# Bounds of four count blocks in one load, the lay ahead of the keep, and two-bit counts read as fp16 in a graph network kernel

## The diff under test

In the count loop VectorE and TensorE load the bounds of all four blocks of a group at its head, and no longer within the second block; ScalarE lays two blocks before it keeps one, in place of after. In the relation sums the conversion is gone: the words of 0 to 3 are read as fp16, in which the integer n stands for n times 2^-24, and the sums are scaled by 2^24 in the factor that divides by the count.

```diff
+WHOLE = 2.0 ** 24
...
         def spans(eng, w):
-            bounds = ((0, T), (FIX + 1, T + FIX + 1), (NT - T, NT + WC * (T + FIX + 1)), (0, 1)) * 2
-            found = load_row(eng, k.cnt_row[:, ds(w, 2), :].rearrange("a w c -> a (w c)"), bounds)
-            return found[0:3], found[4:7]
+            bounds = ((0, T), (FIX + 1, T + FIX + 1), (NT - T, NT + WC * (T + FIX + 1)), (0, 1)) * SETS
+            found = load_row(eng, k.cnt_row[:, ds(w, SETS), :].rearrange("a w c -> a (w c)"), bounds)
+            return [found[4 * u:4 * u + 3] for u in range(SETS)]
...
                 following = spans(v, w)          # and the same on TensorE
                 for u in range(SETS):
-                    first, end, place = following[u % 2]
+                    first, end, place = following[u]
...
-                    if u == 1:
-                        following = spans(v, w + 2)
                     for s in range(1, STEPS):
                         fixed(w, u, s)
...
                 for u in range(PER):
-                    keep(w, u)
                     if u % 2 == 0:
                         lay_two(w, u + 2)
+                    keep(w, u)
...
# relation_sums
-        count = [b[:, :, :].bitcast(BF16) for b in bits]
+        count = [b[:, :, :].bitcast(F16) for b in bits]
...
-            def number(w, r):
-                wait_alone(v, cut, w * NREL + (r + 1 + 2 * NREL), passed[0])
-                v.tensor_copy(count[r], bits[r][:, :, :]).then_inc(made_v, 1)
...
-                    own.do(v.tensor_scalar(over[:, :], sums[:, :, 3 * D], 1.0, None, ALU.max))
+                    own.do(v.tensor_scalar(over[:, :], sums[:, :, 3 * D], WHOLE, 1.0, ALU.mult, ALU.max))
                     own.do(v.reciprocal(over[:, :], over[:, :]))
-                    own.do(v.tensor_scalar(inv, over[:, :], k.whole[:, 0:1], None, ALU.mult))
+                    own.do(v.tensor_scalar(inv, over[:, :], k.whole[:, 0:1], WHOLE, ALU.mult, ALU.mult))
...
                     cut_out(w, u, r)
-                    if r - 1 in BY_V:
-                        number(w, r - 1)
...
-        @block.scalar
-        def _(act):
-            def window(w, u):
-                for r in BY_A:
-                    act.wait_ge(cut, w * NREL + (r + 1 + 2 * NREL))
-                    act.activation(count[r], bits[r][:, :, :], ACT.Copy).then_inc(made_a, 1)
-            windows(act, window)
...
                 for r in range(NREL):
-                    made(pe, w, r, 2)
+                    wait_alone(pe, cut, w * NREL + (r + 1 + 2 * NREL), passed[2])
```

More of the change, by code:

```diff
@@ L480, in _ @@
                              more_l[:, ds(slot, 1), :].rearrange("p a n -> p (a n)"), False).then_inc(more_used, 1)
-                    if u == 1:
-                        following = spans(pe, w + 2)
                     for s in range(1, STEPS):
@@ L516, in _ @@
                 for u in range(PER):
-                    keep(w, u)
                     if u % 2 == 0:
                         lay_two(w, u + 2)
+                    keep(w, u)
             for u in range(PER):
-                keep(WC - PER, u)
                 if u % 2 == 0 and u + 2 < PER:
                     lay_two(WC - PER, u + 2)
+                keep(WC - PER, u)
         @block.sync
@@ L1758, in relation_sums @@
         sem = lambda n: k.sem(f"{name}_{n}")
-        BY_V = (1, 4, 6)
-        BY_A = tuple(r for r in range(NREL) if r not in BY_V)
         packed = [sb(f"packed{u}", [P, W, P], U16) for u in range(2)]
         bits = [sb(f"bits{r}", [P, W, P], U16) for r in range(NREL)]
-        count = [b[:, :, :].bitcast(BF16) for b in bits]
+        count = [b[:, :, :].bitcast(F16) for b in bits]
         over = sb("inv", [P, NREL], F32)
@@ L1769, in relation_sums @@
         packed_in = [sem(f"packed_in{u}") for u in range(2)]
-        cut, made_a, made_v, used, freed, own_v = map(
-            sem, ("cut", "made_a", "made_v", "used", "freed", "own"))
+        cut, used, freed, own_v = map(sem, ("cut", "used", "freed", "own"))
         passed = [sem(f"passed{e}") for e in range(3)]
@@ L1779, in windows @@
                 body(w + 1, 0)
-        def made(eng, w, r, e):
-            by, sem_ = (BY_V, made_v) if r in BY_V else (BY_A, made_a)
-            wait_alone(eng, sem_, w * len(by) + (by.index(r) + 1), passed[e])
         @block.sync
```

## The computation

```python
# N_NODES = 3125, E = 103125, D = 64, 8 edge types
for l in range(2):                                  # the relational layer, twice
    h = jnp.einsum('nd,rdf->rnf', x, W[l])
    msg = h[edge_type, src]
    comb = dst * 8 + edge_type
    cnt = segment_sum(ones(src.shape), comb, num_segments=N_NODES * 8)
    norm = 1.0 / jnp.clip(cnt[comb], 1.0)
    x = segment_sum(msg * norm[:, None], dst, num_segments=N_NODES) + x @ root[l] + b[l]
```

## The kernel as it stood

| | us |
|---|---|
| median of 3 runs | 5429.28 (5424.74 to 5430.27) |
| the profiled execution's own time | 5429.03 |
| its span | 5427.4 |
| TensorE, VectorE, ScalarE busy over the span | 3836.7, 3721.2, 2076.8 |
| count loop, 60 to 670 us: TensorE, VectorE, ScalarE busy | 448.23, 514.92, 268.51 |
| first relation pass, 4425 to 4875 us: TensorE, VectorE, ScalarE busy | 422.49, 384.49, 347.83 |

### One profiled run, no edit

How to read it: one execution, slowest core, us unless ns; L and a number is a source line. 1 busy time by engine, 2 the same in 40 slices (tenths; PEclk the granted TensorE clock), 3 DMA queues, 4 the chain that set the end, 5 groups by cost and what they waited for, 6 DMA issues and landing times. The chain is left out here.

```text
span 5427.4 us, 105778 instructions
## 1 busy us (share of the span) xinstructions
PE 3836.7 (71%) x31278; PEld 2926.8 (54%) x31283; DVE 3721.2 (69%) x8862; ACT 2076.8 (38%) x2842; POOL 1418.3 (26%) x1703
## 2 busy tenths in 40 slices
PE   4777776725454544454455699998999879988997
PEld 2333376714444444444444455554555559986997
DVE  7888767755566555665662477774777678886887
ACT  2444433011111111111111256563556658765885
POOL 0000000017777777777777000000000000000000
PEclk8999888955555555555555699997999969996998
DMA  1111144722222222222212122111122121102111
GB/s 41 71 72 60 72 179 155 271 46 61 60 60 60 61 60 58 56 65 55 60 48 48 44 73 69 64 55 56 63 70 72 43 74 48 48 30 81 48 48 31
DMA packets 235329, 371.54 MB, mean 68 GB/s; under 512 B 169839, under 2 KB 175973, under 8 KB 235142
## 3 DMA queue, kind: packets, MB, share of 16 engines
q1 hardware_dynamic: 190006, 264.11, 15.0%
q0 software_dynamic: 41536, 85.08, 5.9%
q10 hardware_dynamic: 3600, 20.48, 0.9%
HBM read 292.58 MB, written 76.99 MB: 68 GB/s over the span
## 5 line engine op out<-in xcount | busy, mean ns | idle before, releaser
L1073 POOL DMA_INDIRECT en_got<-edge_q,en_now x1296 | 1302.6, 1005 | 409.4 <-issue 320.7
L1262 PE MATMUL en_t<-ident,en_got 128*128 128x128 f32 x1296 | 361.2, 434 | 963.6 <-DVE en_got L1156 963.6
L1300 ACT ACTIVATE en_hid<-en_t 128x512 f32<-128x512 f32 x324 | 193.4, 597 | 1655.3 <-DMA en_got<-edge_q,en_now 1187.2
L1262 PEld LDWEIGHTS en_t<-ident,en_got 128*128 128x128 f32 x1296 | 231.6, 217 | 1042.0 <-DVE en_got L1156 1042.0
L1270 PEld LDWEIGHTS en_o<-en_w2s,en_hid 128*128 128x128 f32 x2592 | 582.7, 333 | 0.0
L1270 PE MATMUL en_o<-en_w2s,en_hid 128*128 128x64 f32 x2592 | 577.4, 411 | 0.0
L1156 DVE TENSOR_TENSOR en_got<-en_got,p (+1 forms) x324 | 224.6, 693 | 439.8 <-ACTq L1294 398.8
L459 PE MATMUL cnt_ps<-cnt_hot_l,cnt_hot_k 128*128 128x400 bf16 x1600 | 353.1, 355 | 157.3 <-DVE cnt_hot_l L422 82.2
L1856 PE MATMUL r0s_ps<-hp,r0s_bits 128*128 128x194 bf16 x5000 | 422.5, 247 | 29.1 <-DVE r0s_bits L1807 16.0
L1856 PEld LDWEIGHTS r0s_ps<-hp,r0s_bits 128*128 128x128 bf16 x5000 | 417.2, 98 | 34.3 <-issue 34.0
L1856 PE MATMUL r1s_ps<-hp,r1s_bits 128*128 128x192 bf16 x5000 | 418.1, 245 | 13.8 <-ACT r1s_bits L1843 13.1
(11 more groups left out here) (384 smaller groups left out, 7118.6 us busy)
## 6 DMA issues: line engine op xcount, KB each, us to landing
en_got<-edge_q,en_now POOLq DMA_INDIRECT x1296, 2.5
count_panels<-cnt_panel SPq DMA_DIRECT2D x25, 800.0 KB, 3.4
type_panels<-cnt_panel SPq DMA_DIRECT2D x25, 800.0 KB, 4.8
c0s_panel<-count_panels SPq DMA_DIRECT2D x25, 800.0 KB, 4.4
count_rows<-c0s_rows ACTq DMA_DIRECT2D x25, 800.0 KB, 3.5
c1s_panel<-count_panels SPq DMA_DIRECT2D x25, 800.0 KB, 5.3
c1s_rows<-count_rows SPq DMA_DIRECT2D x25, 800.0 KB, 7.0
en_raw<-count_panels SPq DMA_DIRECT2D x25, 800.0 KB
```

Of the source, the lines that this page charges most:

```text
L1073: pool.indirect_dma_start(out=got[:, i, j, :], out_offset=None, in_=k.q[:, :], in_offset=bass.IndirectOffsetOnAxis(ap=now[i][:, j:j + 1], ...
L1262: last = pe.transpose(tps[i % 2][:, j * P:(j + 1) * P], got[:, i, j, :], k.ident[:, :])
L1300: act.activation(hid[i % 2][:, :], tps[i % 2][:, :], ACT.Relu).then_inc(lined, 1)
```

## Timing with the edit

Change in run time: -1.7%.

The changed kernel takes 5336.15 us (median of 4 runs, 5333.97 to 5343.99) against 5428.47 us before: ratio 0.9833, 95% interval 0.9816 to 0.985, 92.3 us less.

The account below looks back on a forecast made before the run. VectorE plus its gaps was taken to bound the count loop, TensorE plus its gaps the relation sums. 5429 less 42 (loop) less 22 (sums) gave 5365 us, 8 times in 10 between 5325 and 5402.

Parts of the forecast that it names:

- all 71.9 us as gone: Count loop: with the lay before the keep, VectorE's 71.9 us of waits for ScalarE's lay all go.
- what VectorE's loads of bounds cost: Count loop, head of each group: loading sixteen registers at once leaves 0.6 us visible in each of 50 groups, 30 us added.
- 17.8 us that the profile puts down to TensorE: Count loop: VectorE's 17.8 us of gaps waiting for TensorE stay.
- 42 were predicted: Count loop: net 42 us less, from 71.9 us of lay waits gone and 30 us of visible loads added.
- TensorE has slack and hides its own load: Count loop: TensorE's own load of bounds adds no time, so VectorE's 17.8 us of waits for it stay.
- The second term: Relation sums: without the conversions, 16.0 us of waits go and each pass starts 3 us sooner; net 22 us.
- The start: Relation sums: each of the two passes starts 3 us sooner.
- The wait in each window: First relation pass: TensorE's 16.0 us of waits for the conversion on VectorE go.
- The second pass was called free of gaps: Second relation pass: 5000 matmuls run from 4968.6 to 5387.1 without gaps, so only the sooner start, 3 us, is gained.
- The rival named as the strongest: Relation sums: fp16 weights cost 9 ns more per matmul, adding 90 us, about 5455 us; slower by over 0.2% had 0.05.
- ScalarE's and VectorE's saved work: Relation sums: the large fall in both engines' work brings nothing more, with 83.7 to 84.5 ns per matmul unchanged.

## Afterwards

### Why the prediction held, and where its terms were off

The main cause of the 92.3 us is the order on ScalarE. Before, it copied out block u before it laid the keys of blocks u+2 and u+3 (wrote the tiles that VectorE compares with), so VectorE, the engine that limits the count loop, stood for the lay 89 times, 71.9 us in all. With that order alone turned round the kernel took 5362.07 us against 5421.03 us, 59.0 us less, and the loop fell from 603.7 to 541.4 us. The prediction had this mechanism, and took all 71.9 us as gone: 68.2 us went, and 3.7 us ahead of the first block stayed.

The step that failed is the next one, what VectorE's loads of bounds cost. The prediction added 30 us for sixteen registers at the head of each group (0.6 us in each of 50), and kept 17.8 us that the profile puts down to TensorE. The 0.6 us was not far off: in the kernel after, VectorE stands 23.5 us behind these loads. But 16.8 of the 17.8 us, with 1.4 us of issue, were no waits for TensorE. They were VectorE's own load of eight registers within the second block, with the operation 0.57 us behind the end of the load, and the change takes this load away. So the loads show 5.3 us more than before (18.2 to 23.5) where 30 were added, and VectorE's other waits rose from 1.4 to 7.5 us where none was added. Nor are sixteen registers what brings the 23.5 us: with the order alone turned round, and eight registers loaded twice a group, VectorE stood 23.4 us behind its loads. In the kernel before, the load at the head ran while VectorE stood for the lay and did not show as a gap of its own.

The prediction put nothing for VectorE's busy time, which fell by 8.2 us (514.92 to 506.68) for the same 2054 operations: their durations summed to 4.0 us less (675.1 to 671.1), and they overlapped by 4.3 us more. Why each is a little shorter stays open. Gaps less 56.8 us and busy time less 8.2 us are 65.0 of the loop's 66.5 us, where 42 were predicted.

The prediction also said that TensorE has slack and hides its own load. That was true only because of the other edit. A load of eight registers took TensorE 592 ns, one of sixteen 1107 ns, and with the register operations around the load of sixteen TensorE stood 1.8 us at the head of a group. With the old order of ScalarE this stop delays block 0, its copy-out, the lay behind that, and VectorE at block 2, where its mean wait rose from 0.71 to 1.77 us. With the bounds of four blocks loaded at once and nothing else changed the kernel was slower, 5464.41 against 5421.03 us; with TensorE alone loading them so, 42.4 us slower; with VectorE alone, 5.3 us, an interval of 0.9999 to 1.0018 that holds no change. Once the lay comes early the same stop costs nothing that the runs can show: both edits of the loop gave 5362.79 us, the order alone 5362.07 us. So the edit that the change is named for brought no measurable gain here, and would have lost 43 us by itself.

The second term, 22 us in the relation sums, had the right parts and was too small. TensorE limits both passes, and the conversions to bf16 were on its path only at the start of a pass and once in each window. With the counts read as fp16 alone the kernel took 26.9 us less. In the trace of the full change the passes lost 23.1 and 7.3 us. The start was as predicted, 2.9 us sooner in each pass. The wait in each window, between the fourth and the fifth type, was mis-sized: the row of idle time gave 16.0 us in the first pass, the spacing of matmuls 19.9 us. The second pass was called free of gaps, as 83.7 ns a matmul looked like the pace itself, but a gap of 0.2 us a window, 4.5 us, was in that average. An average over a stage can't tell a pace from small gaps; the spacing within a group can.

The rival named as the strongest, fp16 weights at a slower pace, did not occur: matmuls within a type lie 83.7 ns apart with bf16 weights and 83.6 ns with fp16, and a weight load has a median of 98 ns with both. The Trainium skill ("TensorE: Matmul & The Clock Gate", Weight-path perf modes) says of fp8 that without its double mode it runs at the speed of bf16, as the array takes one element per cell and cycle whatever its width. The equal spacing here is in line with that, though fp16 and bf16 have one width and no run here has fp8.

ScalarE's and VectorE's saved work bought nothing beyond these gaps, as predicted: ScalarE's busy time fell by 695.7 us (2076.8 to 1381.1), and the two passes by 30.4 us.

Timed apart, both loop edits took off 58.2 us and the fp16 edit 26.9 us, 85.1 us against 92.3 us together. As ratios they give 0.9892 x 0.9949 = 0.984, within the interval of the full change (0.9816 to 0.985), so the runs show no difference.

### What to carry to other kernels

When one engine both empties a buffer and prepares the input of a later step, put first what the limiting engine waits for next; the copy-out usually has buffers to spare. A stop on an engine with slack is free only if no wait of the limiting engine hangs on it: follow the chain from that stop (here TensorE, copy-out, lay, VectorE) before it is called hidden, and take the parts of a combined change apart, as one can be a loss that another covers. A conversion on engines off the path is worth the gaps that it leaves on the limiting engine, and no more. And before a wait is kept or struck from a sum, see what the waiting engine's own queue did in it: the name beside the wait can be that of an engine that had long been done.

### What the runs showed of the hardware

A load of registers from SBUF takes time by the register. The kernel before, and below it the kernel after (engine's queue, operation, count, shortest/median/longest ns; eight registers before, sixteen after):

```profile
L338 PEldq TENSOR_LOAD <-cnt_row x102: 587/592/2317, 57.9 to 5395.2; - x102
L338 DVEq TENSOR_LOAD <-cnt_row x102: 594/602/2361, 58.0 to 5395.3; - x102
```

```profile
L339 PEldq TENSOR_LOAD <-cnt_row x52: 1102/1107/2317, 58.3 to 5302.8; - x52
L339 DVEq TENSOR_LOAD <-cnt_row x52: 1101/1105/2358, 58.4 to 5303.3; - x52
```

By the medians one load of sixteen saves 77 ns on TensorE over two of eight (2 x 592 - 1107). But 24 of TensorE's 100 loads in the count loop of the kernel before, and 19 of VectorE's, took 0.9 to 1.8 us. All lie within the second block of every second group, near the stores of the panels that SyncE issues every eight blocks. In the kernel after no load of sixteen in the loop took over 1.4 us. No run isolates the cause. TensorE's loads as a rule begin about 0.4 us before the end of its last matmul, so its matmuls stop for the rest of the load and the register operations behind it. In the kernel after:

```profile
353.40 0.85 PE L458 MATMUL cnt_ps<-cnt_hot_l,cnt_hot_k 128*128 128x400 bf16 x4
...
356.07 0.85 PE L458 MATMUL cnt_ps<-cnt_hot_l,cnt_hot_k 128*128 128x400 bf16 x4 [1.82 <-DVE cnt_hot_l L423]
```

VectorE takes 2.3 us from the start of a load of sixteen to the first operation behind it, and shows 0.15 to 1.8 us of that in 24 of 49 groups and nothing in the others, where operations queued before the load still ran: 23.5 us in the whole loop. The Trainium skill ("Perfetto Trace Analysis", Sequencer Loop) has a sequencer read instructions one after another, put engine instructions into a queue and execute control instructions itself; both observations agree with that.

Integers 0 to 3 in 16-bit words, read as fp16 numbers far below the smallest normal one, went through TensorE at the pace of the converted counts (83.6 against 83.7 ns).
